# x and the residual rows of a graph-attention kernel added by accumulating transfers, three layer norms moved from VectorE to ScalarE

**Trace summary.** How to read it: one execution, slowest core, us unless ns; L and a number is a source line. 1 busy time by engine, 2 the same in 40 slices (tenths; PEclk the granted TensorE clock), 3 DMA queues, 4 the chain that set the end, 5 groups by cost and what they waited for, 6 DMA issues and landing times.

```text
span 972.9 us, 21786 instructions
## 1 busy us (share of the span) xinstructions
PE 940.4 (97%) x9818; PEld 851.1 (87%) x9818; DVE 449.8 (46%) x1066; ACT 123.1 (13%) x284; POOL 67.4 (7%) x98
## 2 busy tenths in 40 slices
PE   7889999997999999999999999999999999999997
PEld 4789999996888888899999999999999999988886
DVE  3999999993464656211112222122122343443233
ACT  4451101011511111000000000000000000000000
POOL 4642322000000000000000000000000000000000
PEclk9899999998999999999999999999999999999999
DMA  9979999900000000000000000000000000000000
GB/s 303 108 81 106 122 106 122 101 22 2 2 2 1 2 1 1 2 1 1 1 1 1 2 1 1 1 1 1 2 1 1 1 1 1 1 12 11 23 23 22
DMA packets 24176, 29.10 MB, mean 30 GB/s; under 512 B 1440, under 2 KB 22432, under 8 KB 23584
## 3 DMA queue, kind: packets, MB, share of 16 engines
q0 software_dynamic: 17408, 16.78, 18.4%
q1 hardware_dynamic: 6400, 11.01, 3.1%
q10 hardware_dynamic: 288, 0.13, 0.1%
HBM read 76.15 MB, written 2.10 MB: 80 GB/s over the span
## 4 chain that ended last, share of the span: by engine, by line
PE 87%; DVE 8%; issue 3%; DMA 1%; ACT 0%; POOL 0%; DVEq 0%; POOLq 0%
PE bank L1341 57%; PE bank L1287 12%; DVE work L677 5%; PE bank L1175 4%; PE bank L1173 4%; PE bank L1176 4%; PE bank L1351 3%; DMA adj<-adj_blocks 1%; PE bank L1250 1%; PE bank L1264 1%; PE bank L1281 1%; DVE xh L709 1%; DVE tmp L763 1%; DVE stats L773 1%; PE bank L1219 0%
## 5 line engine op out<-in xcount | busy, mean ns | idle before, releaser
L1341 PE MATMUL bank<-work,adj 128*128 128x256 f16 x5120 | 580.5, 273 | 0.0
L1341 PEld LDWEIGHTS bank<-work,adj 128*128 128x128 fp8e4 x5120 | 501.2, 98 | 56.7 <-DVE work L1031 0.3
L1173 PE MATMUL bank<-xh,work 128*128 (+1 forms) x1024 | 180.6, 221 | 13.4 <-DVE work L677 13.1
L1084 DVE SCALAR_TENSOR_TENSOR h<-bank,scales,h 128x256 f32<-128x256 f32 x64 | 31.0, 484 | 340.3 <-ACT h L645 340.3
L1175 PE MATMUL bank<-xh,work 128*128 (+1 forms) x1024 | 180.3, 224 | 0.0
L1176 PE MATMUL bank<-xh,work 128*128 (+1 forms) x1024 | 180.2, 220 | 0.0
L677 DVE SCALAR_TENSOR_TENSOR work<-h,r_words,adj 128x1024 f32<-128x1024 f32 x128 | 163.5, 1315 | 5.6 <-PE bank L1176 3.4
L1287 PE MATMUL bank<-work,adj 128*128 128x257 f16 x1024 | 118.3, 274 | 0.6 <-DVE work L948 0.6
L1173 PEld LDWEIGHTS bank<-xh,work 128*128 128x128 f16 x1024 | 99.8, 97 | 17.6 <-issue 17.6
L1287 PEld LDWEIGHTS bank<-work,adj 128*128 128x128 fp8e4 x1024 | 100.3, 98 | 15.2 <-DVE work L948 0.9
L1176 PEld LDWEIGHTS bank<-xh,work 128*128 128x128 f16 x1024 | 102.6, 100 | 0.0
(11 more groups left out here) (152 smaller groups left out, 413.8 us busy)
## 6 DMA issues: line engine op xcount, KB each, us to landing
adj<-adj_blocks POOLq DMA_DIRECT2D x64, 256.0 KB, 19.6
adj<-in_t SPq DMA_DIRECT2D x4, 1024.0 KB, 9.8
adj<-x_nodes SPq DMA_DIRECT2D x4, 512.0 KB, 14.3
tmp<-x_nodes SPq DMA_DIRECT2D x4, 512.0 KB, 5.1
out<-h SPq DMA_DIRECT2D x7, 256.0 KB, 2.2
th<-theta SPq DMA_DIRECT2D x1, 320.0 KB, 21.6
out<-h SPq DMA_DIRECT2D x2, 128.0 KB, 1.8
w_sb<-w SPq DMA_DIRECT2D x1, 128.0 KB, 2.5
```

Source lines behind the costliest of these rows:

```text
L1084: last = stt(new_b3[:, 2 * pair:2 * pair + 2, :], sums(n)[pair][:, :, 0, :], scale, low_sums(n, pair), ALU.mult, ALU.add)
L1173: mm(att_acc(c, t), top, y_top, start=(first and t % PER_BANK == 0), stop=False, skip_group_check=True)
L1341: last = mm(sums(n)[u // 2][:, u % 2, :, :].rearrange("p q d -> p (q d)"), adj3[:, j, t * P:(t + 1) * P], src[:, j, :, :].rearrange("p q d ...
```

**Old kernel.**

- three runs: 974.60, 972.74, 973.91 us, median 973.91 us
- profiled execution: 974.74 us, span of the core 972.9 us
- busy over the span: TensorE 940.4 us (97%), VectorE 449.8, ScalarE 123.1, GpSimd 67.4
- attention, four spans of rows: their last matmuls (L1219) end at 89.43, 136.81, 183.53 and 230.25 us
- 128x1024 additions of GpSimd (L423, L426): at 15.19, 21.46 and 25.57 us, 2.77, 2.34 and 2.35 us long
- smallest split of r on VectorE (L703, 4 columns): 0.17 us at 18.67 us, and 1.92 us at 29.08 us
- VectorE's join of two row tiles: about 0.53 + 0.50 + 0.25 us, four times per span
- TensorE clock granted: 0.77 of full from 20 to 30 us, 0.89 to 40 us, then 1.00 to 220 us

**Computes.**

```python
def reference(...):
    # layer 0: graph attention
    in_fts = einsum('ne,he->nh', inlayer2, W1)
    logits = adj * ((in_fts @ w2 + b2)[:, None] + (in_fts @ w3 + b3)[None, :])
    coefs = softmax(leaky_relu(logits, 0.01) + (-1e9 where adj == 0), axis=1)
    x = layernorm(x + coefs @ x)
    # layer 1: one diffusion step, a projection and a relu
    x = layernorm(x + relu((inv_deg * A') @ x @ W.T + b))     # A' = alpha * adj + (1 - alpha) * I
    # layer 2: Chebyshev polynomial of adj of degree 4, theta is 5 x 128 x 128
    x = layernorm(x + sum_k coeff[k] * T_k(adj) @ x @ theta[k])
    # layer 3
    return layernorm(x + adj @ x)
```

**Modification.**

- The sum of x: four transfers put 1,024 columns of x each to `x_wide`, the last three adding to what is there; each is issued when the one before has landed. VectorE reduces the eight row blocks at tile 25, ScalarE and VectorE make the scaled halves. GpSimd's additions and scalings of x go; its work on theta stays.
- The residual of spans 0 to 2: ScalarE scales the PSUM sums into `xr`, and a transfer that GpSimd issues adds the rows of x to it. GpSimd issues it after adj transfer 27, 45 or 61, and waits there until ScalarE has scaled.
- The norm of these spans: ScalarE takes row sums and the sums of squares by accumulating activations. VectorE keeps the reciprocal of the softmax sums (at tile 5), and that of the root with the shift (at tile 28, 28 and 24). The fourth span goes as before.

```diff
+        row_sums = tmp[:, 1280:1280 + SPAN_TILES]
+        low_mean = tmp[:, 1280 + SPAN_TILES:1280 + 2 * SPAN_TILES]
...
+        RESIDUAL_AT = (27, 45, 61)
...
             def load_residual(c):
 
-                if c >= 1:
-                    sp.wait_ge(h1_ready, SPAN_TILES * c)
-                else:
-                    sp.wait_ge(norms_done, 1)
+                sp.wait_ge(h1_ready, SPAN_TILES * c)
                 sp.dma_start(xr, x_nodes[:, c * SPAN_TILES:(c + 1) * SPAN_TILES, :]).then_inc(xr_in, 16)
 
-            for c in range(SPANS):
-                load_residual(c)
+            load_residual(SPANS - 1)
...
-            x_steps = [0]
-
-            def x_step(ins):
-
-                x_steps[0] += 1
-                ins.then_inc(x_wide_ready, 1)
-                pool.wait_ge(x_wide_ready, x_steps[0])
-
             def add_x(k):
 
-                pool.wait_ge(x_in[k], 16)
-                more = x_stage[:, k * CHUNK_TILES:(k + 1) * CHUNK_TILES, :].rearrange("p t d -> p (t d)")
-                if k == 1:
-                    pool.wait_ge(x_in[0], 16)
-                    x_step(nc.gpsimd.tensor_tensor(x_wide, x_stage[:, 0:CHUNK_TILES, :].rearrange("p t d -> p (t d)"),
-                                                   more, ALU.add))
-                else:
-                    x_step(nc.gpsimd.tensor_tensor(x_wide, x_wide, more, ALU.add))
+                if k >= 1:
+                    pool.wait_ge(x_wide_in, 16 * k)
+                pool.dma_start(x_wide.rearrange("p (t d) -> p t d", t=CHUNK_TILES),
+                               x_nodes[:, k * CHUNK_TILES:(k + 1) * CHUNK_TILES, :],
+                               accum_op=ALU.add if k >= 1 else ALU.bypass).then_inc(x_wide_in, 16)
+
+            def add_residual(c):
+
+                pool.wait_ge(att_scaled, SPAN_TILES * (c + 1))
+                pool.dma_start(xr, x_nodes[:, c * SPAN_TILES:(c + 1) * SPAN_TILES, :], accum_op=ALU.add)\
+                    .then_inc(residual_in, 16)
 
             pool.wait_ge(in2_in[1], 16)
             load_adj(0)
@@ -432,18 +435,10 @@
             load_adj(2)
             load_adj(3)
             for k in range(1, SPANS):
-                add_x(k)
+                add_x(k - 1)
                 load_adj(2 + 2 * k)
                 load_adj(3 + 2 * k)
-            for width in (4 * D, 2 * D):
-                x_step(nc.gpsimd.tensor_tensor(x_wide[:, 0:width], x_wide[:, 0:width], x_wide[:, width:2 * width],
-                                               ALU.add))
-            x_step(nc.gpsimd.tensor_tensor(x_wide[:, 0:D], x_wide[:, 0:D], x_wide[:, D:2 * D], ALU.add))
-            nc.gpsimd.tensor_scalar(x_alone[:, 0:D], x_wide[:, 0:D], ALONE, 1.0, ALU.mult, ALU.mult)
-            x_step(nc.gpsimd.tensor_scalar(alone_x[:, 0, 0:D], x_wide[:, 0:D], ALONE_X, 1.0, ALU.mult, ALU.mult))
-            x_step(nc.gpsimd.tensor_scalar(x_wide[:, 0:D], x_wide[:, 0:D], ALONE_X, 1.0, ALU.mult, ALU.mult))
-            nc.gpsimd.tensor_tensor(alone_x[:, 1, 0:D], x_wide[:, 0:D], alone_x[:, 0, 0:D], ALU.subtract)\
-                .then_inc(x_alone_ready, 1)
+            add_x(SPANS - 1)
...
                 load_adj(load)
+                if load in RESIDUAL_AT:
+                    add_residual(RESIDUAL_AT.index(load))
...
+            act.wait_ge(x_summed, 1)
+            nc.scalar.mul(alone_x[:, 0, 0:D], x_alone[:, 0:D], ALONE_X).then_inc(alone_high_ready, 1)
             act.wait_ge(y_high_ready, T)
             act.wait_ge(x_alone_ready, 1)
+            nc.scalar.mul(x_alone[:, 0:D], x_alone[:, 0:D], ALONE)
             nc.scalar.activation(y_squares, y_parts[:, :, 0, 0:D], ACT.Square, accum_out=limits[:, 4:5])\
                 .then_inc(y_squared, 1)
 
             def att_root(c):
 
-                act.wait_ge(var_ready, c + 1)
+                act.wait_ge(var_ready, 1)
                 nc.scalar.activation(std[:, :], mv3[:, :, 1], ACT.Sqrt, bias=eps_col[:, :]).then_inc(std_ready, 1)
 
             act.wait_ge(part_scale_var, 1)
             nc.scalar.activation(small[:, 4:6], small[:, 2:4], ACT.Sqrt).then_inc(part_scale_root, 1)
             for c in range(SPANS - 1):
-                att_root(c)
+                rows_of = lambda t: h3d[:, c * SPAN_TILES + t, :]
+                act.wait_ge(inv_ready, c + 1)
+                if c == 0:
+                    act.wait_ge(norms_done, 1)
+                for t in range(SPAN_TILES):
+                    nc.scalar.mul(xr[:, t, :], att_acc(c, t, slice(0, D)), inv_denom[:, t:t + 1])\
+                        .then_inc(att_scaled, 1)
+                act.wait_ge(residual_in, 16 * (c + 1))
+                for t in range(SPAN_TILES):
+                    last = nc.scalar.activation(rows_of(t), xr[:, t, :], ACT.Identity, accum_out=row_sums[:, t:t + 1])
+                last.then_inc(att_summed, 1)
+                act.wait_ge(att_summed, c + 1)
+                nc.scalar.mul(low_mean[:, :], row_sums[:, :], -1.0 / D).then_inc(mean_ready, 1)
+                act.wait_ge(mean_ready, c + 1)
+                for t in range(SPAN_TILES):
+                    last = nc.scalar.activation(rows_of(t), xr[:, t, :], ACT.Square, bias=low_mean[:, t:t + 1],
+                                                accum_out=mv3[:, t, 1:2])
+                last.then_inc(att_squared, 1)
+                act.wait_ge(att_squared, c + 1)
+                nc.scalar.activation(std[:, :], mv3[:, :, 1], ACT.Sqrt, bias=eps_col[:, :], scale=1.0 / D)\
+                    .then_inc(std_ready, 1)
                 act.wait_ge(norm_ready, c + 1)
                 for t in range(SPAN_TILES):
-                    nc.scalar.activation(h3d[:, c * SPAN_TILES + t, :], xr[:, t, :], ACT.Identity,
+                    nc.scalar.activation(rows_of(t), xr[:, t, :], ACT.Identity,
                                          bias=shift[:, t:t + 1], scale=rstd[:, t:t + 1]).then_inc(h1_ready, 1)
...
-            def att_shift():
-                stt(shift[:, :], mv3[:, :, 0], -1.0, rstd[:, :], ALU.mult, ALU.mult).then_inc(norm_ready, 1)
+            def att_inverse(c):
+
+                dve.wait_ge(att_done, c + 1)
+                for b in range(SPAN_BANKS):
+                    k = min(PER_BANK, SPAN_TILES - b * PER_BANK)
+                    sums = bank[SPAN_BANKS * (c % 2) + b][:, 0:k * DX].rearrange("p (t w) -> p t w", w=DX)[:, :, D]
+                    last = nc.vector.reciprocal(inv_denom[:, b * PER_BANK:b * PER_BANK + k], sums)
+                last.then_inc(inv_ready, 1)
+
+            def att_shift(c):
+
+                dve.wait_ge(std_ready, c + 1)
+                nc.vector.reciprocal(rstd[:, :], std[:, :]).then_inc(rstd_ready, 1)
+                dve.wait_ge(rstd_ready, c + 1)
+                tt(shift[:, :], low_mean[:, :], rstd[:, :], ALU.mult).then_inc(norm_ready, 1)
 
             def att_norm(c, t):
...
+            def sum_x():
+
+                dve.wait_ge(x_wide_in, 16 * SPANS)
+                nc.vector.reduce_sum(x_alone[:, 0:D], x_wide.rearrange("p (t d) -> p d t", t=CHUNK_TILES), AX.X)\
+                    .then_inc(x_summed, 1)
+
+            def alone_low():
+
+                dve.wait_ge(alone_high_ready, 1)
+                stt(alone_x[:, 1, 0:D], x_alone[:, 0:D], ALONE_X, alone_x[:, 0, 0:D], ALU.mult, ALU.subtract)\
+                    .then_inc(x_alone_ready, 1)
...
+            SUM_X_AT = 25
...
-            JOIN_AT, ADD_AT, RSTD_AT = 3, (4, 6, 8, 10), 14
+            JOIN_AT, SHIFT_AT = 5, {1: 28, 2: 28, 3: 24}
...
+                    if n == SUM_X_AT:
+                        sum_x()
+                    if n == SUM_X_AT + 3:
+                        alone_low()
...
                     if c >= 1:
                         if j == JOIN_AT:
-                            dve.wait_ge(att_done, c)
-                            att_scalars(c - 1)
-                            dve.wait_ge(xr_in, 16 * c)
-                        if j in ADD_AT:
-                            tiles = range(j - 4, j - 2)
-                            att_add(c - 1, tiles)
-                            att_stats(tiles)
-                            last = att_aggregate(tiles)
-                            if j == ADD_AT[-1]:
-                                last.then_inc(var_ready, 1)
-                        if j == RSTD_AT:
-                            att_rstd(c - 1)
-                            att_shift()
+                            att_inverse(c - 1)
+                        if j == SHIFT_AT[c]:
+                            att_shift(c - 1)
```

More of the change, by code:

```diff
@@ L176, in gnn_kernel @@
         xr_in = sem("xr_in")
+        residual_in = sem("residual_in")
+        inv_ready = sem("inv_ready")
+        att_scaled = sem("att_scaled")
+        att_summed = sem("att_summed")
+        mean_ready = sem("mean_ready")
+        att_squared = sem("att_squared")
+        rstd_ready = sem("rstd_ready")
         out_stored = [sem("out_stored0"), sem("out_stored1")]
@@ L198, in gnn_kernel @@
         y_ready = sem("y_ready")
-        x_wide_ready = sem("x_wide_ready")
```

(7 more changed lines are left out.)

**After the run.** New time over old: 0.9951, so close to no change.

The changed kernel takes 968.77 us (968.09 to 969.97, 4 runs) against 973.85 us before (972.74 to 974.60, 4 runs): 5.1 us or 0.5% less, ratio 0.9951 with an interval of 0.9940 to 0.9962. 964.7 us was forecast, a gain of 9 us. The profiled span is 966.7 us.

The account below looks back on a forecast made before the run. VectorE was taken to bound early attention and TensorE the later part. Gains of 6.5 and 4 us less 1.4 us gave 9 us, so 964.7 us, from 960.5 to 969.5, with nothing changed after attention.

Parts of the forecast that it names:

- the two halves of the forecast: In attention: 6.5 us early on VectorE less 1.4 us of added work, and 4 us in the later spans.
- GpSimd's additions stretch VectorE's operations at the start: Early attention: VectorE operations run long beside GpSimd adding x; transfers give back about 2.0, 2.8 and 1.7 us, 6.5 in all.
- The forecast's 2.8 us for the second tile: Early attention: about 2.8 us given back where a weight tile took 4.07 us, against 1.18 us for one alone.
- That this gain stays on the path: Early attention: VectorE bounds the early part, so the 6.5 us given back there are on the path.
- VectorE's join holds up three later spans: Span starts: join, statistics and aggregation on VectorE delay TensorE; moving them gives 1.8 us, then 1.2 us per span, 4 in all.
- ScalarE's longer chain ends in time: Later spans: scale, transfer, sum, squares and root take an estimated 20 us, ending before VectorE needs it at tile 24 or 28.
- The reduction over x and the subtraction: First span, tiles 25 and 28: reducing 1,024 strided values and a small subtraction add about 1.4 us on the path.
- GpSimd's queue waits for ScalarE, and adj transfers are late but in time: Attention: queue waits and 2 MB more of x delay adj transfers, which stay 5 us or more ahead of use.
- The slow side that was feared: All three spans: lead used up, VectorE waits 5 us each, start delayed by x transfers; about 978 us, slower 0.06.

**Why the prediction was right about the side and short of the size.**

The kernel went from 973.85 to 968.77 us, 5.1 us faster; 9 us were forecast. **The main cause of the gain:** VectorE's join of attention spans went to ScalarE, and the three spans after the first now run at TensorE's own pace, 45.17 us each instead of 47.38, 46.72 and 46.72 us. The residual and norm part alone brought the kernel to 968.36 us. **The main cause of the shortfall:** TensorE stood still for 7 us in the first span, waiting for the theta squares (the squares of a later layer's weights, which GpSimd forms and two TensorE matmuls sum) from GpSimd, whose queue was held up by the chained transfers of x. With these theta matmuls moved from behind weight tile 13 to behind tile 19 the changed kernel took 964.67 us; the same move left the kernel before at 973.62 us.

That the time still came out within the stated range, near its upper end of 969.5 us, is in part luck: of the two halves of the forecast, the sum of x (6.5 - 1.4 = 5.1 us) brought nothing, and the later spans brought 1.3 us more than expected.

- **GpSimd's additions stretch VectorE's operations at the start, worth 6.5 us.** Right as a mechanism. Without them two weight tiles fell from 3.19 and 4.07 us to 1.28 us each, and an operation on 4 columns from 1.92 to 0.16 us, which is 6.5 us. With only the residual and norm part in, GpSimd adding x as before, they took 2.75, 4.07 and 1.92 us; with only the sum of x moved to transfers, the two tiles took 1.28 and 1.27 us. So the additions are the cause. The amount changes from one execution to the next: in another trace of a kernel with GpSimd's additions the first tile took 1.93 us, and by that trace these operations give back 5.2 us. (The forecast's 2.8 us for the second tile doesn't follow from the two lengths it names, 4.07 and 1.18 us; a tile alone takes 1.28 us in the timeline, which gives 2.79 us.) The Trainium skill (GPSIMD Engine Reference, 1. Specifications) says that GpSimd and VectorE share their SBUF interfaces and contend when a VectorE instruction has two SBUF inputs or is in a 2-port mode; the trace agrees, as the weight tile reads two, and took 4.07 us beside an addition of 2.35 us.
- **That this gain stays on the path.** Wrong, and this is the step that failed. On VectorE the lead had even grown to 7.8 us by its last split of row blocks of x (55.67 against 63.49 us). The prediction followed VectorE and adj's arrival, and not the third thing that GpSimd's queue carries: the theta squares. Each transfer that adds x waits for the one before to land, 15.05, 6.06 and 4.77 us, so the squares came at 56.86 instead of 51.60 us, while TensorE reached its use of them at 50.0 instead of 58.1 us. A slack of 6.5 us became a wait of 7 us, the granted clock fell, and VectorE waited 4.67 us for a slot. The first span ended 0.3 us earlier than before in the traces; with the theta matmuls moved, 4.6 us earlier. The 7.8 us went like this: 4.7 us in VectorE's wait for a slot, 1.1 us in a weight tile that ran beside GpSimd's forming of the squares, and 1.7 us in the reduction (the point on it below), which leaves 0.3 us. With the theta matmuls moved, the lead was 7.5 us, and without the 4.7 us the same sum leaves 4.7 us, against the 4.6 us measured. With only the sum of x moved to transfers the kernel took 973.67 us, no change. The tile with the 1.1 us took 2.35 instead of 1.28 us. In the kernel before, the same operation of GpSimd held up two splits of row blocks instead, by 1.0 us (1.60 instead of 0.60 us at 50.16 us). It fell ahead of the last split there and behind it here, so about 1 us of the 7.8 us was never a gain.
- **VectorE's join holds up three later spans, worth 4 us.** Right, and a little small: 5.3 us. In these spans TensorE's matmuls waited 3.5 us for weight tiles before and not at all after, and in the kernel before the chain of waits runs through VectorE's weight tiles and join at the start of each, in the third span from 138.33 to 153.2 us. The forecast took TensorE's pace as 45.5 us a span; it is 45.17 us.
- **ScalarE's longer chain ends in time.** Right in its outcome; the length wasn't 20 us but 14 to 21 us, from the first scaling (94.11, 138.65, 183.82 us) to the root (108.24, 159.67 and 202.24 us). The spans show none of it, since VectorE took the root at tile 24 or 28 without waiting.
- **The reduction over x and the subtraction cost 1.4 us.** A little small: they took 1.93 and 0.29 us. On the path they cost 1.7 us: ahead of the reduction VectorE was 1.94 us earlier than before (75.23 against 77.17 us), and the span ended 0.28 us earlier. The subtraction is no part of it, since the chain of waits runs through VectorE for the last time in the attention with the tile at 78.27 us, and the subtraction starts at 81.84 us. The weight tile of equal size, from which it was estimated, wasn't a measure for it.
- **GpSimd's queue waits for ScalarE, and adj transfers are late but in time.** Right. GpSimd stood 16.3, 9.8 and 11.5 us for the scaled rows, and from 85 to 225 us VectorE waited for TensorE alone, 7.7 us. The slow side that was feared, a start delayed and then data missing in each later span, didn't come; what did come was a wait of another engine on the same queue.

The sum with the terms as measured: 5.3 us from the later spans and 0.3 us from the first, so attention ends 5.6 us earlier in the one trace than in the other; between the medians it is 5.1 us.

**What to carry to other kernels.**

Before an in-order queue is given a wait, list everything that it carries and who reads each item, not only the transfers: here the item that hurt was a set of squares read by another engine in the middle of its own program. Slack shrinks from both ends, as the consumer gets faster (8.1 us) and the producer later (5.3 us); compare it with the sum of the two. Where such a read isn't urgent, move it later in the consumer's program: six tiles later cost nothing in the kernel before and gave 4.1 us after.

**What the runs showed that was not expected.**

- GpSimd's additions held back even a tiny operation: VectorE's subtraction on 4 columns took 1.92 us before and 0.16 us without them, and a copy of one row of 1,024 elements 2.69 us and 0.68 us. GpSimd's squares, 1.25 us long, stretched a weight tile from 1.28 to 2.35 us in the same way. Its issuing of four adj transfers, 2.92 us from 42.89 us on, left a weight tile beside it at 1.28 us.
- The first of the four transfers of x took 16.9 us from issue to landing, behind four adj transfers and beside those of SyncE; the next took 7.9 us. That what stands ahead of a transfer sets the price of waiting for it is the likely reading; no run here varied it.
- A single wait of 7 us put TensorE at the lower of its clocks for its next work, up to 62.8 us: matmuls of 0.11 us each instead of 0.058 us.
